# A dense bias product, distances behind group 1, and gates computed by halves in a fused GNN layer

## The edit

The bias row of the messages becomes the first two rows of a tile that is zero elsewhere (GpSimd makes the operand of it in three steps), and is multiplied as fp32r by a tile of ones on all partitions. The warm-up products between the transposes go; others wait for the statistics and for rstd. Distances and exponentials move behind group 1. The reset and candidate gates run in two halves instead of three pieces, and the update gate, still in pieces, comes last. half_h and its carry steps go: h is taken off the candidate before the product with the update gate, and is added whole to the residual. Banks of PSUM are dealt out anew.

```diff
-WARM_UP, WARM_MORE, WARM_FILL = 8, 2, 3
+WARM_UP, WARM_STATS, WARM_RSTD = 8, 2, 2
-        B_OWN, B_PAIR = (1, 4, 1), (0, 5, 0)
-        B_DIST, B_AGG = (2, 3, 6, 7), (2, 3)
-        B_R, B_Z, B_IN = (6, 5, 6), (7, 1, 7), (4, 0, 2)
+        B_OWN, B_PAIR = (1, 2, 1), (0, 3, 0)
+        B_DIST, B_AGG = (6, 7, 4, 5), (6, 7)
+        B_R, B_IN, B_Z = (4, 5), (2, 0), (3, 1, 7)
...
+            pool.wait_ge(s_row, 16)
+            pool.tensor_scalar(brow_hi[:], brow[:], 1.0, 0.0, ALU.mult, ALU.add).then_inc(brow_hi_done, 1)
+            pool.wait_ge(ident_set, 1)
+            pool.wait_ge(brow_hi_done, 1)
+            pool.tensor_scalar(brow_low_row[:], brow_hi[:].bitcast(f32), ident[:, 1:2], 0.0, ALU.mult, ALU.add)\
+                .then_inc(brow_low_done, 1)
+            pool.wait_ge(brow_low_done, 1)
+            pool.tensor_tensor(brow_parts[:], brow[:], brow_low_row[:], ALU.subtract).then_inc(bias_set, 1)
             pool.wait_ge(rows_done, 1)
             pool.tensor_scalar(minus_rows[:], rows[:], -1.0, 0.0, ALU.mult, ALU.add).then_inc(minus_rows_done, 1)
...
-            for k in range(2):
-                pool.tensor_scalar(slots(half_h[:, halves(k)]), by_slot(h[:, halves(k)]), 0.5, 0.0, ALU.mult, ALU.add)\
-                    .then_inc(half_done, 1)
...
# ScalarE: order of the tail
             reset_tanh(0)
+            cand_tanh(0)
             update_tanh(0)
-            cand_tanh(0)
             reset_tanh(1)
+            cand_tanh(1)
             update_tanh(1)
-            cand_tanh(1)
-            reset_tanh(2)
             update_tanh(2)
-            cand_tanh(2)
...
# VectorE
+            def change(c):
+                at = halves(1 - c)
+                dve.wait_ge(cand_done, c + 1)
+                dve.tensor_tensor(slots(cand[:, at]), slots(cand[:, at]), by_slot(h[:, at]), ALU.subtract).then_inc(e_done, 1)
...
-            for k in (1, 0):
-                dve.tensor_tensor(res[:, halves(k)], res[:, halves(k)], half_h[:, halves(k)], ALU.add).then_inc(rh_done, 1)
+            residual(1)
             reset(0)
+            residual(0)
             candidate(0)
+            change(0)
+            kept(0)
+            update(0)
             reset(1)
-            kept(0)
             candidate(1)
-            update(0)
-            carry(1)
-            carry_sum(1)
-            reset(2)
-            kept(1)
-            update(1)
-            carry(2)
-            carry_sum(2)
-            candidate(2)
-            kept(2)
-            update(2)
+            change(1)
+            for q in (1, 2):
+                kept(q)
+                update(q)
...
# TensorE
             warm(WARM_UP)
-            pe.wait_ge(s_row, 16)
+            pe.wait_ge(st_done, 2)
+            warm(WARM_STATS)
+            pe.wait_ge(ones_r_set, 1)
+            pe.wait_ge(bias_set, 1)
             for q in range(2):
-                message_bias(q)
-            warm(WARM_MORE)
+                pe.matmul(message_lot(q), ones_r[:], brow_parts[:].unsqueeze(1).to_broadcast([P, HALF_TILES, P]),
+                          start=True, stop=False)
+            pe.wait_ge(rstd_done, 1)
+            warm(WARM_RSTD)
             pe.wait_ge(ident_set, 1)
-            transpose_x(0, 2, 0)
-            warm(WARM_FILL)
-            transpose_x(1, 1, 1)
+            transpose_x(0, 2)
+            transpose_x(1, 1)
...
-            pe.wait_ge(factor_done, 2)
-            pe.wait_ge(lin_act, 2)
-            pe.wait_ge(c1_act, 2)
-            distances()
             pe.wait_ge(ms_act, 2)
...
-            pe.wait_ge(gn_act, 1)
             filter_part(own_out(1), wa, xa, [(t if t < 4 else 12, 0, t) for t in range(5)]).then_inc(own_mm, 1)
-            pe.wait_ge(gn_act, 2)
             filter_part(pair_out(1, 0), wa, xa, [(4 + 2 * t, 1, t) for t in range(5)])
             filter_part(pair_out(1, 1), wa, xa, [(5 + 2 * t, 2, t) for t in range(4)]).then_inc(pair_mm, 1)
+            pe.wait_ge(factor_done, 2)
+            pe.wait_ge(lin_act, 2)
+            pe.wait_ge(gn_act, 2)
+            distances()
...
+            reset_part(0, HID, hid, first=True)
+            pe.wait_ge(wg_lo_done, 2)
+            pe.wait_ge(xcl_done, 1)
+            reset_part(0, CON, con)
+            reset_part(1, HID, hid, first=True)
+            pe.wait_ge(agl_done, 2)
+            reset_part(0, AGG, agg, last_=True).then_inc(r_mm, 1)
+            update_part(0, HID, hid, first=True)
+            cand_part(0, AGG, agg, first=True)
+            cand_part(0, CON, con, last_=True).then_inc(in_mm, 1)
+            update_part(0, CON, con)
+            update_part(0, AGG, agg, last_=True).then_inc(z_mm, 1)
+            pe.wait_ge(xcl_done, 2)
+            reset_part(1, CON, con)
+            reset_part(1, AGG, agg, last_=True).then_inc(r_mm, 1)
+            cand_part(1, CON, con, first=True)
+            cand_part(1, AGG, agg, last_=True).then_inc(in_mm, 1)
             for q in (1, 2):
...
+                update_part(q, HID, hid, first=True)
+                update_part(q, CON, con)
+                update_part(q, AGG, agg, last_=True).then_inc(z_mm, 1)
```

More of the change, by code:

```diff
@@ L44, with gnn_layer @@
 G_R, G_Z, G_N = range(3)
-def gnn_layer(nc, x_tok, x_chan, mask_t, first, bias_row, w2, wg, out):
+def gnn_layer(nc, x_tok, x_chan, mask_t, first, bias_rows, w2, wg, out):
     f32, f32r = mybir.dt.float32, mybir.dt.float32r
@@ L60, in gnn_layer @@
         wse_sb, vcol = first_sb[:, 2 * P:2 * P + FEAT], first_sb[:, 2 * P + FEAT:FIRST]
-        brow = sb("brow", [1, P])
+        brow, brow_hi, brow_low_row = sb("brow", [P, P]), sb("brow_hi", [P, P], f32r), sb("brow_low_row", [P, P])
+        brow_parts, ones_r = sb("brow_parts", [P, P], f32r), sb("ones_r", [P, P], f32r)
+        p_own, p_sum = sb("p_own", [P, QB]), sb("p_sum", [P, 2 * QB])
         w2_raw, w2_sum = sb("w2_raw", [P, TAPS, P]), sb("w2_sum", [P, N_SUMS, P])
@@ L85, in gnn_layer @@
         xb_hi, xb_lo = sb("xb_hi", [P, 3, CORE_B, UC], f32r), sb("xb_lo", [P, 3, CORE_B, UC], f32r)
-        p_own, p_sum = sb("p_own", [P, QB]), sb("p_sum", [P, 2 * QB])
         base, xc = sb("base", [P, TOK]), sb("xc", [P, TOK])
@@ L93, in gnn_layer @@
         agg_hi, agg_lo = sb("agg_hi", [P, TOK], f32r), sb("agg_lo", [P, TOK], f32r)
-        ghn, res, half_h = sb("ghn", [P, TOK]), sb("res", [P, TOK]), sb("half_h", [P, TOK])
+        ghn, res = sb("ghn", [P, TOK]), sb("res", [P, TOK])
         tr, tz, cand, final = (sb(n, [P, TOK]) for n in ("tr", "tz", "cand", "final"))
@@ L107, in gnn_layer @@
             sem(n) for n in ("s_first", "s_row", "s_w2", "s_wg", "s_mask", "s_res"))
-        pool_chain, ident_set, half_set, ones_set, pad_set = (
-            sem(n) for n in ("pool_chain", "ident_set", "half_set", "ones_set", "pad_set"))
+        pool_chain, ident_set, half_set, ones_set, ones_r_set, pad_set = (
+            sem(n) for n in ("pool_chain", "ident_set", "half_set", "ones_set", "ones_r_set", "pad_set"))
         rows_done, minus_rows_done, twice_rows_done, base_f_done = (
@@ L136, in gnn_layer @@
                              "cand_done"))
-        half_done, rh_done, zh_first, zr_first, zh_done, zr_done, nk_done, y_done = (
-            sem(n) for n in ("half_done", "rh_done", "zh_first", "zr_first", "zh_done", "zr_done", "nk_done", "y_done"))
+        rh_done, brow_zero, brow_hi_done, brow_low_done, bias_set, e_done, nk_done, y_done = (
+            sem(n) for n in ("rh_done", "brow_zero", "brow_hi_done", "brow_low_done", "bias_set", "e_done", "nk_done",
+                             "y_done"))
         def halves(k):
@@ L220, in _ @@
                 .then_inc(base_f_done, 1)
-            pool.wait_ge(h_done, 2)
-            for k in range(2):
-                pool.tensor_scalar(slots(half_h[:, halves(k)]), by_slot(h[:, halves(k)]), 0.5, 0.0, ALU.mult, ALU.add)\
-                    .then_inc(half_done, 1)
[L227 to L233, removed]
         @block.scalar
@@ L239, in _ @@
                 act.dma_start(xt[:, at], x_tok[:, at]).then_inc(s_x[g], 16)
-            act.dma_start(brow[:], bias_row).then_inc(s_row, 16)
+            act.wait_ge(brow_zero, 1)
+            act.dma_start(brow[0:2], bias_rows).then_inc(s_row, 16)
             def centre(t):
@@ L264, in content_hi, with messages_evac, space_line, aggregate_hi @@
                 act.activation(xc_hi[:, halves(2 - c)], xc[:, halves(2 - c)], ACT.Relu).then_inc(xch_done, 1)
-            def reset_tanh(q):
-                act.wait_ge(r_mm, q + 1)
-                act.activation(tr[:, PIECES[q]], bank[B_R[q]][:, 0:width(q)], ACT.Tanh, bias=bias_c[:, 2:3], scale=0.5)\
+            def messages_evac(q):
+                act.wait_ge(ms_mm, q + 1)
+                act.activation(msg[:, half_tiles(q)], message_lot(q), ACT.Relu).then_inc(ms_act, 1)
+            def space_line(k):
+                act.wait_ge(se_mm, 1)
+                act.activation(s_lin[:, k], bank[B_SE][:, 0:N_NODE], ACT.Identity, bias=base_f[:, k:k + 1],
```

(173 more changed lines are left out.)

## What the kernel has to compute

```python
h = jnp.maximum(_layernorm(x, axis=-1), 0.0)
# inside the layer, x is h
h1 = relu(bn1(conv1d(xc, conv1_w)))                 # width 1
x_conv = relu(bn2(conv1d(h1, conv2_w, pad 8)) + xc) # width 17
s = x @ w_se.T + b_se                               # 3 values a node
dist = sq[:, :, None] + sq[:, None, :] - 2.0 * einsum('bnd,bmd->bnm', s, s)
A = jnp.exp(-dist) * mask
msg = relu(x @ w_msg.T + b_msg)
x_nmp = einsum('bnm,bmd->bnd', A, msg)
gi = concatenate([x_conv, x_nmp], -1) @ w_ih.T + b_ih
gh = x @ w_hh.T + b_hh
r = sigmoid(gi_r + gh_r); z = sigmoid(gi_z + gh_z)
nn_ = tanh(gi_n + r * gh_n)
out = x_input + (1.0 - z) * nn_ + z * x
```

## The kernel as it stood

| | |
|---|---|
| time, median of 3 | 60.59 us (60.4 to 61.47) |
| profiled execution, its own time | 60.31 us |
| its span, slowest core | 58.5 us |
| spans of the eight cores | 54.9 to 58.5 us |
| PE busy | 50.2 us (86%) |
| DVE busy | 41.4 us (71%) |
| ACT busy | 25.4 us (43%) |
| POOL busy | 9.1 us (16%) |

### Its profile

One profiled execution on the slowest core, in us unless ns is written; L12 is line 12 of the kernel. 1 busy time (PEld: TensorE's weight loads), 2 busy tenths in 40 slices (PEclk: granted clock), 3 DMA queues, 4 the chain that ended last, 5 costly groups with the idle time before them and its releaser, 6 DMA issues.

```text
span 58.5 us, 819 instructions; the slowest of 8 cores (54.9 to 58.5 us)
## 1 busy us (share of the span) xinstructions
PE 50.2 (86%) x288; PEld 41.9 (72%) x288; DVE 41.4 (71%) x97; ACT 25.4 (43%) x46; POOL 9.1 (16%) x18
## 2 busy tenths in 40 slices
PE   2999999999999999992899999999999999980000
PEld 2994329995299888670999999988788899970000
DVE  1159962202999999999799999994492447999530
ACT  0434620404999289789980000403700945270300
POOL 4204792002900000000000000000000088000000
PEclk9999999999999999999999999999999999999996
DMA  0697989499900000000000000000000000022202
GB/s 0 197 210 147 292 292 331 158 222 431 395 31 0 11 6 0 0 0 0 0 0 0 0 0 0 11 0 0 0 0 0 0 0 0 0 83 97 90 4 86
DMA packets 1733, 4.52 MB, mean 77 GB/s; under 512 B 193, under 2 KB 1090, under 8 KB 1474
## 3 DMA queue, kind: packets, MB, share of 16 engines
q1 hardware_dynamic: 1440, 4.22, 23.5%
q10 hardware_dynamic: 290, 0.26, 1.4%
HBM read 3.96 MB, written 0.52 MB: 77 GB/s over the span
## 4 chain that ended last, share of the span: by engine, by line
PE 78%; DVE 8%; ACT 5%; issue 3%; DVEq 0%
PE bank L591 31%; PE bank L596 16%; PE bank L601 12%; PE bank L620 6%; ACT bank L260 3%; PE bank L627 3%; PE bank L617 3%; PE bank L610 3%; DVE cand L419 3%; DVE final L428 2%; PE bank L653 2%; DVE half_h L408 1%; ACT ghn L326 1%; PE bank L635 1%; ACT cand L278 1%
## 5 line engine op out<-in xcount | busy, mean ns | idle before, releaser
L601 PEld LDWEIGHTS bank<-ones 128*128 128x128 f32 x32 | 7.3, 326 | 2.5 <-issue 1.5
L601 PE MATMUL bank<-ones 128*128 128x128 f32 x32 | 8.2, 422 | 1.0 <-DVE ones L430 1.0
L231 POOL TENSOR_TENSOR half_h<-tz,half_h 128x512 f32<-128x512 f32 x1 | 1.3, 1304 | 30.7 <-ACT tz L273 30.7
L591 PE MATMUL bank<-xa_hi,wa_hi 128*128 128x256 f32 x14 | 4.1, 290 | 1.2 <-ACT ghn L326 1.2
L395 DVE SCALAR_TENSOR_TENSOR tr<-tr,ghn 128x256 f32<-128x256 f32 (+1 forms) x3 | 2.3, 774 | 3.0 <-ACT tr L268 3.0
L374 DVE CAST h_hi<-h 128x512 fp32r<-128x512 f32 x2 | 0.9, 426 | 4.7 <-ACT h L251 4.7
L591 PE MATMUL bank<-xa_lo,wa_hi 128*128 128x256 f32 x14 | 4.0, 285 | 0.0
L591 PE MATMUL bank<-xa_hi,wa_lo 128*128 128x256 f32 x14 | 4.0, 284 | 0.0
L264 ACT ACTIVATE xc_hi<-xc 128x512 fp32r<-128x512 f32 x2 | 1.3, 628 | 6.0 <-DVE xc L538 6.0
L596 PE MATMUL bank<-dif,w_sum 128*128 128x256 f32 x16 | 3.8, 379 | 0.0
L591 PEld LDWEIGHTS bank<-xa_hi,wa_hi 128*128 128x128 f32 x14 | 2.6, 188 | 1.6 <-issue 1.6
(11 more groups left out here) (126 smaller groups left out, 141.0 us busy)
## 6 DMA issues: line engine op xcount, KB each, us to landing
w_raw<-w SPq DMA_DIRECT2D x1, 1088.0 KB, 8.7
mask<-mask_t SPq DMA_DIRECT2D x1, 1024.0 KB, 4.8
wg_raw<-wg SPq DMA_DIRECT2D x1, 576.0 KB, 9.6
res<-x_chan SPq DMA_DIRECT2D x1, 512.0 KB, 5.6
xt<-x_tok ACTq DMA_DIRECT2D x2, 128.0 KB, 3.4
xt<-x_tok SPq DMA_DIRECT2D x2, 128.0 KB, 3.2
out<-final SPq DMA_DIRECT2D x1, 256.0 KB, 2.6
out<-final SPq DMA_DIRECT2D x2, 128.0 KB, 1.9
```

The costliest lines, as they stand in the source:

```text
L591: last = pe.matmul(out_, w, x, start=first and q == 0, stop=last_ and q == len(pairs) - 1)
L601: pe.matmul(bank[B_WARM][:, 0:P], ones[:], ones[:], start=True, stop=True)
```

## On the chip

Change in run time: -5.9%.

The changed kernel takes 57.34 us (median of 4, 56.76 to 57.65), against 60.98 us before in the same series: ratio 0.941, 95% interval 0.928 to 0.954. That is faster, but by 3.6 us and not by the 5.2 forecast; the time lies just above the range. The ratio, and the columns of means in the table of experiments, leave out executions in which one die ran slower than the other at a lower clock, or which lay over 1.5% above the fastest of their kernel; of the changed kernel's four, 56.76 and 57.08 us are counted (mean 56.92). The profiled execution took 56.76 us, its slowest core 55.0 us.

A forecast was written before the change was run, and what follows sets the result against it. TensorE was taken to bound the kernel, busy for 86% of the span; front 3.4, middle 1.4 and gates 0.3 sum to 5.1 us off 60.6, so 55.5; predicted 55.4 us, range 53.6 to 57.3.

The forecast's parts named there:

- the first term: Front, up to the last input transpose: dense bias product and fewer warm-ups end the transposes at 10.2, not 13.61; 3.4 us earlier.
- which hides under this: Front: GpSimd's three new steps delay the first rstd by about half a microsecond, hidden under TensorE's warm-ups, bias product and transposes.
- My layout: Front on TensorE: two warm-ups at 5.9, bias from 6.8, two warm-ups, eight transposes from 8.5, done at 10.2.
- a slower core's transfers: Whole kernel: some of the predicted gain may be lost to transfers on a slower core; no size given.
- The middle: Ahead of group 1: TensorE's wait for ghn behind four exponentials goes once distances move behind group 1; gain 1.4 us.
- The tail: Gates, last TensorE product to last final: VectorE work falls from 3.7 to about 3.4 us; gain 0.3.
- The conv2 weights: Front: these weights land at 10.8, before their first use at about 11.5, so they don't bind.
- The strongest way to the other side: TensorE's new pauses keep the low rate through conv1, messages and group 0, doubling 10.5 us: about 66 us; slower given 0.03.

## Afterwards

### Why the forecast had the direction and missed the size

**The main cause of the gain**, 3.6 us (60.98 to 57.34, ratio 0.928 to 0.954): on the slowest core TensorE begins group 0 1.5 us earlier, as the message bias is now a dense product of 1.2 us and not one of 3.7 us on one partition, and it no longer stands idle ahead of group 1 (1.4 us). The front with its dense bias product is worth 1.5 us in the trace (start to group 0, 17.97 to 16.48 us) and 1.5 to 2.0 us by time (with the front of before put back alone the kernel took 58.83 us). The distances behind group 1 are worth 1.4 us in the trace, on each of the eight cores (19.7 us from group 0 to the aggregation with them put ahead again, 18.3 without; TensorE then stands behind four exponentials and the evacuation of the candidate gate's hidden part). By time this is not resolved: that kernel took 58.46 us, but 56.92 in its one execution that counts. The gates by halves add 0.65 us within a core by the trace, but with the old gates put back the kernel took 57.06 us, so its time does not show them.

**The step that failed** is the first term: 3.4 us for the front. The forecast said that GpSimd's new steps delay rstd by half a microsecond, "which hides under this". On the slowest core the row of the bias landed at 5.4 (4.1 to 4.6 on the other seven); the steps with their hops took 1.4 us; rstd started at 7.22, 1.1 us after its variances were there. Transposes ended at 11.24 and not at 10.2: the bias product began 0.3 us later than laid out, took 1.2 us and not 0.8, and the warm-up products behind it took 0.3 us more; with rstd done only at 8.23 these could hardly have begun before 8.31 anyway. conv1 then took 2.69 us and not 1.81, as TensorE was still at the low rate in it, where the sum had its time of before. 1.0 and 0.9 make up the missing 1.9 us. The runs show it: without GpSimd's three steps, but with the fetch kept and waited for, 55.29 us; without both, 55.62 us (counted means 55.16 and 55.08 against 56.92), and conv1 took no more than 2.01 us on any core of either. So about 1.8 us sat in the steps behind a late row, and the forecast of 55.4 is what the kernel takes without them (both left out the message bias). With the whole bias computed, but its steps behind rstd and its product behind conv1, the kernel took 56.48 us, and no core lagged. What the traces do not separate is how much of the 1.8 us came through rstd and how much through the bias product, nor why TensorE stayed at the low rate for so long on that core.

**Why the profile could mislead.** The sum was made of rows of one core, core 2 of before, whose tokens came early (first statistics at 3.60) and whose bias row had landed before 4.8. It was the slowest for another reason than a late row: TensorE stayed at the low rate until 13.1 us there. My layout repaired that core, to about 53.4 us; after the change the cores with an early row and early tokens are at 52.5 to 52.7, and another cause picks the slowest. The metric is the slowest of eight, and a 1 KB transfer that lands anywhere from 4.1 to 5.5 on eight cores decides which that is: in all three kept traces of kernels with the three steps ahead of rstd, the slowest core's row landed at 5.4 us or later. The forecast named "a slower core's transfers" as a small loss, and gave it no price.

**The middle**, 1.4 us for the distances behind group 1, was right: 1.42 us, and group 1 began with no wait. **The tail**, 0.3 us, was right in kind and under-sized: the last final came 3.25 us after the last TensorE product, where 3.4 was laid out and 3.7 was before, and from the aggregation on 0.55 us were won. **The conv2 weights**, said not to bind, landed at 11.5 instead of 10.8, VectorE used them at 12.46, and they did not bind. **The strongest way to the other side**, TensorE kept at the low rate through conv1, messages and group 0 by its pauses, happened in its first step only: conv1 on one core of eight of the profiled execution, 0.9 us; group 0 took 6.08 us on both sides.

**The rate of TensorE.** On the slowest core before, products ran without a gap from 1.04 us, 3.7 us of them on one partition, and transposes still took 0.21 us until 13.1, and 0.11 at 13.5. On another core of the same execution (core 5) the same warm-up products from 1.04 us were followed by a bias product of 2.18 us, and four transposes in 0.44 us at 7.65. The Trainium skill, "TensorE: Matmul & The Clock Gate", section on the HAM clock gate, says that the low clock is the default state and that activity releases it. The traces agree in part: core 5 is as it says, the slowest core is not. On cores where the full rate came early, the same bias product took 1.98 instead of 3.78 us. This is in large part why the cores spread over 3.5 us before (58.95 to 55.4), and why the changed front gains on slow cores alone.

### What to carry to other kernels

Where the metric is the slowest of several cores, read the same two or three marks (landing of each small fetch, first use, first big product) on every core, not the chain of one; a sum of rows of the slowest core says what becomes of that core, and not which core is the slowest afterwards. Ahead of adding steps to an engine's in-order queue, ask what stands behind them and on what they wait: here three cheap GpSimd steps behind a small fetch held rstd and the bias product, and cost 1.8 us on the slowest core (56.92 us with them, 55.16 without), while the same fetch without the steps cost nothing (55.16 us with it, 55.08 without). To tell parts of under 1 us apart, compare the same stretch on every core, and the fastest cores of each kernel; in the changed kernel and its variants these scatter by 0.2 to 0.5 us, where the slowest scatter by 0.6 to 2.8.

### What the runs showed of the hardware

The granted clock of the records does not show the low rate at the start. Windows of the kernel before, core 2, TensorE alone (stretch, us, busy and count, granted clock, DMA share, GB/s):

```profile
4.80:8.50 3.70, 3.70 (x6) 1.00 0.89 263
8.50:13.20 4.70, 4.70 (x23) 1.00 0.79 245
13.20:18.00 4.80, 4.80 (x33) 1.00 0.61 254
```

The clock reads 1.00 in all three, yet a transpose takes 0.21 us in the second and 0.11 at the start of the third: the two levels, 1.2 and 2.4 GHz, are to be read from durations here. A fall that comes later is recorded: on core 0 of the same execution, where the bias product had run at the full rate (1.98 us), the granted clock reads 0.50 from 9 to 11 us, and a transpose takes 0.21 us.

GpSimd and VectorE slow each other. VectorE's h_lo and first sum of taps took 1.09 us each before, beside GpSimd's half_h, and 0.69 us after it had gone; with the old gates and half_h put back, half_h started after h_lo had begun, and h_lo took 0.69 and the sum of taps behind it 1.08 us. GpSimd's two bias steps took 0.40 and 0.45 us early, and 0.89 and 0.77 us beside VectorE. The Trainium skill, "SBUF — State Buffer", section on the two separate sides, says that a VectorE operation with two inputs in SBUF and a GpSimd operation that reads SBUF contend for one pair of ports, which the one that starts first holds for its whole instruction. The traces agree that each slows the other, and that h_lo was slowed only where half_h had started first.

A fetch of 1 KB behind two of 128 KB on the same queue landed between 4.1 and 5.5 us on the eight cores of one execution, and at 6.1 in another, 2.4 to 4.5 us after its issue at 1.7.
